# A state-space mixer kernel: low parts moved to VectorE, norms and residual to ScalarE, and a new head

**Trace summary.** One profiled execution on the slowest core, in us unless ns is written; L12 is line 12 of the kernel. 1 busy time (PEld: TensorE's weight loads), 2 busy tenths in 40 slices (PEclk: granted clock), 3 DMA queues, 4 the chain that ended last, 5 costly groups with the idle time before them and its releaser, 6 DMA issues. The chain is left out here.

```text
span 2938.0 us, 35813 instructions
## 1 busy us (share of the span) xinstructions
PE 2661.5 (91%) x11266; PEld 1883.1 (64%) x11266; DVE 1559.3 (53%) x2967; ACT 1043.2 (36%) x1927; POOL 1301.9 (44%) x1489
## 2 busy tenths in 40 slices
PE   8948999999949999999999999999999499999997
PEld 7945555555537777777777777777777355555554
DVE  6843222212137777977778877779876412222221
ACT  5621111111124555545555545545545011111111
POOL 2103544445424544445544445445554044544543
PEclk9657999999969999999999999999999599999998
DMA  7848999999820111101111001111000589999995
GB/s 238 264 129 285 329 330 331 326 311 334 271 68 1 44 47 45 47 4 45 47 47 45 31 18 47 47 45 47 15 34 33 196 267 327 334 324 337 337 335 154
DMA packets 145647, 478.43 MB, mean 163 GB/s; under 512 B 32647, under 2 KB 32903, under 8 KB 145175
## 3 DMA queue, kind: packets, MB, share of 16 engines
q1 hardware_dynamic: 102556, 368.16, 35.1%
q0 software_dynamic: 43008, 109.34, 14.2%
HBM read 401.65 MB, written 92.57 MB: 168 GB/s over the span
## 5 line engine op out<-in xcount | busy, mean ns | idle before, releaser
L1496 PE MATMUL c_chunk<-c_xt_hi,w_in_hi 128*128 128x512 f32 x1024 | 417.6, 408 | 2.3 <-DVE c_xt_lo L1198 1.4
L1497 PE MATMUL c_chunk<-c_xt_lo,w_in_hi 128*128 128x512 f32 x1024 | 409.9, 400 | 0.0
L1498 PE MATMUL c_chunk<-c_xt_hi,w_in_lo 128*128 128x512 f32 x1024 | 409.4, 400 | 0.0
L1216 DVE SCALAR_TENSOR_TENSOR c_temp<-c_xs,c_taps,c_temp 128x512 f32<-128x512 f32 x384 | 371.5, 970 | 28.9 <-ACT c_temp L1382 6.9
L1446 POOL TENSOR_TENSOR c_half_lo<-c_gated,c_half_hi 128x512 fp32r<-128x512 f32 x128 | 198.1, 1548 | 263.2 <-ACT c_half_hi L1344 263.2
L1480 POOL TENSOR_TENSOR c_half_lo<-c_gated,c_half_hi 128x512 fp32r<-128x512 f32 x128 | 166.2, 1298 | 179.8 <-ACT c_half_hi L1352 179.8
L1496 PEld LDWEIGHTS c_chunk<-c_xt_hi,w_in_hi 128*128 128x128 f32 x1024 | 196.1, 191 | 48.6 <-DVE c_xt_lo L1198 1.8
L1498 PEld LDWEIGHTS c_chunk<-c_xt_hi,w_in_lo 128*128 128x128 f32 x1024 | 195.6, 191 | 48.4
L1497 PEld LDWEIGHTS c_chunk<-c_xt_lo,w_in_hi 128*128 128x128 f32 x1024 | 196.3, 192 | 44.6
L1534 PE MATMUL c_out<-c_w_out_hi,c_half_hi 128*128 128x512 f32 x512 | 210.2, 410 | 13.5 <-ACT c_half_hi L1352 13.5
L1535 PE MATMUL c_out<-c_w_out_lo,c_half_hi 128*128 128x512 f32 x512 | 208.3, 407 | 0.0
(11 more groups left out here) (200 smaller groups left out, 5103.8 us busy)
## 6 DMA issues: line engine op xcount, KB each, us to landing
ma_w<-moe_w SPq DMA_DIRECT2D x192, 768.0 KB, 7.4
mb_w<-moe_w SPq DMA_DIRECT2D x192, 768.0 KB, 7.2
r_x<-x SPq DMA_DIRECT2D x16, 1024.0 KB, 5.4
x<-x SPq DMA_DIRECT2D x16, 1024.0 KB, 6.6
c_x<-x SPq DMA_DIRECT2D x16, 1024.0 KB, 5.5
x<-c_x POOLq DMA_DIRECT2D x16, 1024.0 KB, 4.8
out<-c_x POOLq DMA_DIRECT2D x16, 1024.0 KB, 4.8
w_stage<-w_in SPq DMA_DIRECT2D x16, 256.0 KB, 5.5
```

Source lines behind the costliest of these rows:

```text
L1216: conv = dve.scalar_tensor_tensor(out=t, in0=xs[m % 2][:, tap:tap + GW], scalar=taps[:, m, tap:tap + 1], in1=t, op0=ALU.mult, op1=ALU.add)
L1496: pe.matmul(bank, a[0], b[0], start=start, stop=False)
L1497: pe.matmul(bank, a[0], b[1], start=False, stop=False)
L1498: return pe.matmul(bank, a[1], b[0], start=False, stop=stop)
```

**Timings so far.**

- median time: 2939.7 us
- profiled execution: 2939.86 us, span 2938.0 us
- PE / DVE / ACT / POOL busy, whole span: 91% / 53% / 36% / 44%
- mixer, 1200 to 2000 us: PE / DVE / ACT / POOL busy: 751.0 / 639.8 / 412.4 / 395.9 us of 800
- granted clock there: 0.97
- head of the mixer: last expert operation on PE ends, first convolution: 820 us, 869.5 us

**Computes.**

```python
x = x + 0.5 * ffn(layernorm(x))      # 64 experts, top 8, each expert takes at most 128
x = x + mixer(layernorm(x))          # x: (2, 4096, 512)
x = x + 0.5 * ffn(layernorm(x))

def mixer(x):                        # d_inner 1024, dt_rank 32
    xz = einsum('bld,ed->ble', x, W_in);  xs, z = halves of xz
    xc = silu(causal_conv4(xs, conv_w) + conv_b)
    dt = einsum('ble,fe->blf', xc, W_x)[..., :32]
    a  = softplus(einsum('blr,er->ble', dt, W_dt) + b_dt)
    return einsum('ble,de->bld', xc * a * silu(z), W_out) + x
```

**Change tried.** The low parts of xc and y are made by VectorE. Both normalisations are ScalarE operations (scale rstd, bias minus mean times rstd), and the residual x + xn is one more, with scale rstd + 1; the short operands for them come from VectorE and GpSimd. The past columns are copied from xs by VectorE. The separate block before the first step is gone: the rows of step 0 are loaded first, VectorE normalises them, they are turned into four banks, the first input projection follows them part by part, and w_out comes in two halves through the x2t buffer and is parted inside the first step. The stores of a step's result are issued as soon as its statistics are made, and dt's high part is made one chunk earlier.

```diff
--- before.py
+++ after.py
...
         past = [sb(f"past{b}", [P, MC, PAST], F32) for b in range(2)]
         stats = sb("stats", [P, GT, 6], F32)
         mv, mv2 = (sb(f"mv{n}", [P, GT, 3], F32) for n in (1, 2))
+        neg_mean, neg_mean2 = (sb(f"neg_mean{n}", [P, GT], F32) for n in (1, 2))
         rstd, rstd2 = (sb(f"rstd{n}", [P, GT], F32) for n in (1, 2))
+        shift, shift2 = (sb(f"shift{n}", [P, GT], F32) for n in (1, 2))
+        rstd_one = sb("rstd_one", [P, GT], F32)
         router = Router(sb, "rt_", E)
         cnt = sb("cnt", [P, GT * P], BF16)
         rest = sb("rest", [P, PAIRS * P], BF16)
         x_in = [sem(f"x_in{b}") for b in range(2)]
 
 
-        with ExitStack() as prep:
-
-            flat = "p k n -> p (k n)"
-            half = MC // 2
-            parts = [slice(h * half, (h + 1) * half) for h in range(2)]
-            assert D == GW
-            landed = [prep.enter_context(nc.semaphore(f"p_landed{h}")) for h in range(2)]
-            small_in = prep.enter_context(nc.semaphore("p_small_in"))
-            hi_made = prep.enter_context(nc.semaphore("p_hi_made"))
-            block = prep.enter_context(nc.Block())
-
-            @block.sync
-            def _(sp):
-                for h, at in enumerate(parts):
-                    sp.dma_start(gated[:, at, :], w_out[:, at, :]).then_inc(landed[h], 16)
-                for dst, src in ((taps, conv_w), (conv_bias, conv_b), (dt_bias, b_dt)):
-                    sp.dma_start(dst[:], src).then_inc(small_in, 16)
-
-                for b in range(2):
-                    sp.dma_start(X[b][:, :, :], group(x1, b, 0)).then_inc(x_in[b], 16)
-                sp.wait_ge(small_in, 48)
-
-            @block.scalar
-            def _(act):
-                for h, at in enumerate(parts):
-                    act.wait_ge(landed[h], 16)
-                    act.activation(w_out_hi[:, at, :].rearrange(flat), gated[:, at, :].rearrange(flat),
-                                   ACT.Copy).then_inc(hi_made, 1)
-
-            @block.vector
-            def _(dve):
-                for b in range(2):
-                    dve.memset(past[b][:, :, :], 0.0)
-                for h, at in enumerate(parts):
-                    dve.wait_ge(hi_made, h + 1)
-                    dve.tensor_tensor(w_out_lo[:, at, :].rearrange(flat),
-                                      gated[:, at, :].rearrange(flat),
-                                      w_out_hi[:, at, :].rearrange(flat), ALU.subtract)
+        flat = "p k n -> p (k n)"
+        half = MC // 2
+        parts = [slice(h * half, (h + 1) * half) for h in range(2)]
+        stage = x2t
+        assert D == GW and half == KD
+        w_out_in = sem("w_out_in")
+        w_out_hi_made = sem("w_out_hi_made")
+        w_out_made = sem("w_out_made")
+        small_in = sem("small_in")
 
         chunk_ps = [psum(f"chunk{k}") for k in range(2)]
         dt_ps = psum("dt")
...
 
         var_made = sem("var_made")
         rstd_made = sem("rstd_made")
+        shift_made = sem("shift_made")
+        one_made = sem("one_made")
         xn_made = sem("xn_made")
-        res_made = sem("res_made")
         turned = sem("turned")
         xt_hi_made = sem("xt_hi_made")
         xt_made = sem("xt_made")
...
 
         @block.sync
         def _(sp):
+            def stage_w_out(h):
+
+                wait(sp, w_out_made, h)
+                sp.dma_start(stage[:, :, :], w_out[:, parts[h], :]).then_inc(w_out_in, 16)
+
+            sp.dma_start(X[0][:, :, :], group(x1, 0, 0)).then_inc(x_in[0], 16)
+            for dst, src in ((taps, conv_w), (conv_bias, conv_b), (dt_bias, b_dt)):
+                sp.dma_start(dst[:], src).then_inc(small_in, 16)
+            stage_w_out(0)
+            sp.dma_start(X[1][:, :, :], group(x1, 1, 0)).then_inc(x_in[1], 16)
+            stage_w_out(1)
+
             def store_counts(s, i, b):
                 sp.wait_ge(counts_read, s + 1)
                 sp.dma_start(count_rows(counts2, b, i), cnt[:, :].rearrange("q (j t) -> q j t", j=GT))\
...
         def norm1(dve, s, i, b):
 
             dve.wait_ge(x_in[b], i * 16 + 16)
-            row_stats(dve, X[b], stats, mv).then_inc(var_made, 1)
-            dve.drain()
+            row_stats(dve, X[b], stats, mv)
+            dve.tensor_scalar(neg_mean[:, :], mv[:, :, 0], -1.0, None, ALU.mult).then_inc(var_made, 1)
+
+        def one_more(dve, s):
             dve.wait_ge(rstd_made, s + 1)
-            normalise(dve, X[b], XN, mv, rstd).then_inc(xn_made, 1)
+            dve.tensor_scalar(rstd_one[:, :], rstd[:, :], 1.0, None, ALU.add).then_inc(one_made, 1)
+
+        def turn_bank(s, k):
+
+            return out_ps[k] if known(s) and s == 0 else turn_ps
 
         def low_xt(dve, s, k):
             dve.wait_ge(xt_hi_made, s * KD + k + 1)
-            dve.tensor_tensor(xt_lo[:, k, :], turn_ps[:, :], xt_hi[:, k, :], ALU.subtract)\
+            dve.tensor_tensor(xt_lo[:, k, :], turn_bank(s, k)[:, :], xt_hi[:, k, :], ALU.subtract)\
                .then_inc(xt_made, 1)
 
         @block.vector
         def _(dve):
             norm1(dve, 0, 0, 0)
+            for b in range(2):
+                dve.memset(past[b][:, :, :], 0.0)
+            one_more(dve, 0)
+            dve.wait_ge(rstd_made, 1)
+            normalise(dve, X[0], XN, mv, rstd).then_inc(xn_made, 1)
             for k in range(KD):
                 low_xt(dve, 0, k)
+            dve.wait_ge(small_in, 48)
+
+            def low_w_out(h):
+                dve.wait_ge(w_out_hi_made, h + 1)
+                dve.tensor_tensor(w_out_lo[:, parts[h], :].rearrange(flat), stage[:, :, :].rearrange(flat),
+                                  w_out_hi[:, parts[h], :].rearrange(flat), ALU.subtract)\
+                   .then_inc(w_out_made, 1)
 
             def take_past(c, m, b):
                 wait(dve, conv_made, c - 1)
...
                         in1=t, op0=ALU.mult, op1=ALU.add)
                     if tap < PAST - 1:
                         dve.drain()
+                    if tap == 0:
+                        dve.tensor_copy(past[b][:, m, :], xs[m % 2][:, GW:GW + PAST])
                 conv.then_inc(conv_made, 1)
                 if m + 2 < MC:
                     take_past(c + 2, m + 2, b)
+
+            def low_xc(c, m):
+                dve.wait_ge(xc_hi_made, c + 1)
+                dve.tensor_tensor(half_lo[m % 2][:, :], gated[:, m, :], half_hi[m % 2][:, :],
+                                  ALU.subtract).then_inc(xc_made, 1)
+
+            def low_y(v, m):
+                dve.wait_ge(y_hi_made, v + 1)
+                dve.tensor_tensor(half_lo[m % 2][:, :], gated[:, m, :], half_hi[m % 2][:, :],
+                                  ALU.subtract).then_inc(y_parts_made, 1)
 
             def cap(v, m):
                 dve.wait_ge(v_done, v + 1)
...
                         last = dve.tensor_tensor(X[pb][:, j, :], X[pb][:, j, :], out_ps[j][:, :], ALU.add)
                     last.then_inc(x2_made, 1)
                     dve.drain()
-                    row_stats(dve, X[pb], stats, mv2).then_inc(var2_made, 1)
+                    row_stats(dve, X[pb], stats, mv2)
+                    dve.tensor_scalar(neg_mean2[:, :], mv2[:, :, 0], -1.0, None, ALU.mult)\
+                       .then_inc(var2_made, 1)
                 if not over(s):
-                    convolve(s * MC, 0, b)
-                if not first(s):
-                    if over(s):
-                        dve.drain()
-                    else:
-                        wait(dve, turned, s * KD + KD)
-                    dve.wait_ge(rstd2_made, s)
-                    normalise(dve, X[pb], XN, mv2, rstd2).then_inc(xn2_made, 1)
-                if not over(s):
-                    for m in range(1, MC):
+                    for m in range(MC):
                         convolve(s * MC + m, m, b)
+                        if m >= 1:
+                            low_xc(s * MC + m - 1, m - 1)
+                        if first(s) and m == half:
+                            low_w_out(0)
                 if not early(s):
                     weigh(s - 2)
                 if not over(s):
+                    low_xc(s * MC + MC - 1, MC - 1)
+                    if first(s):
+                        low_w_out(1)
 
                     dve.wait_ge(dt_hi_made, s + 1)
                     rows = slice(R, 2 * R)
...
                        .then_inc(dt_made, 1)
                 nb = 1 - b
                 if not over(s + 1):
-
-                    if first(s):
-                        dve.wait_ge(turned, KD)
-                        dve.wait_ge(res_made, 1)
-                    else:
-                        dve.wait_ge(turned2, s * KD)
                     norm1(dve, s + 1, i + b, nb)
                 if not over(s):
                     v = s * MC
                     cap(v, 0)
                     cap(v + 1, 1)
+                    if not over(s + 1):
+                        one_more(dve, s + 1)
                     dve.wait_ge(gate_made, v + MC)
```

(109 more changed lines are left out.)

**Predicted.** TensorE was taken to set the pace in the mixer (busy 751 of 800 us), with VectorE the engine others wait for in the xs phase. 2939.7 - 10 (head) - 25 (steps) = 2905 us, range 2870 to 2938 us.

**Effect.** The edit saved 1.4% of the run time.

The changed kernel took 2892.46 us, the median of four runs (2888.48 to 2903.2), against 2939.31 us for the kernel before in the same comparison: ratio 0.9862, 95% interval 0.9833 to 0.9891. The ratio is not the quotient of the two medians, which lie 46.9 us or 1.6% apart; it puts the gain at 1.4%, some 40 us, and the two profiled executions differ by 46.1 us. The forecast was 2905 us, 2870 to 2938.

A forecast was written before the change was run, and what follows sets the result against it.

The forecast's parts named there:

- the two sums: Whole kernel: 10 us saved at the mixer's head and 25 us in its steps, from 2939.7 to 2905 us.
- the second sum: Steady steps: 20 us from shorter TensorE waits, plus 5 us from a clock that stays up with fewer stops.
- between two convolutions: Steady step: VectorE comes out 4 us ahead, mostly right after the statistics, where a normalisation stood between two convolutions.
- The head: Before step 0: rows about 6 us earlier, four turn banks some 5 us, w_out parting costs perhaps 1 us; together -10 us.
- The low parts: Steady step: sixteen cost VectorE 0.6 us each; GpSimd's absence returns 4 us in convolutions, 3 us or more in softplus products.
- The waits: TensorE in the steps: one wait goes, one shrinks, one stays; 20 us saved.
- The wait for GpSimd's low part: TensorE in the steps: this wait, 17.5 us, goes.
- The wait for xc's high part: TensorE in the steps: this wait, 8.8 us, shrinks.
- The wait for the x2t copy: TensorE in the steps: this wait, 17.6 us, stays, since ScalarE takes four norms in front of the copy.
- The clock: TensorE in the steps: with fewer stops the clock stays up, for another 5 us.
- The strongest way to slower: 16 steps: late low parts make TensorE wait 2 us more each, eating the head's gain; 2960 us; slower had chance 0.09.
- its first half: Steps, in the slower case: low parts stand in VectorE's order behind the next convolution and wait for ScalarE's high parts.

The follow-up runs named there:

- all six other kernels: Follow-ups, each the changed kernel with one thing put back or added: both low parts, both norms, spare GpSimd work, old head, each norm alone; ratios 0.9860 to 1.0014.

**Why the prediction was right, and where its reasons were wrong.**

The change made the kernel faster by 1.4% (ratio 0.9862, interval 0.9833 to 0.9891; medians 2939.31 and 2892.46 us); 2905 us had been forecast, with a range of 2870 to 2938 us. The direction and the range held, and the two sums came near (10 us at the head, 25 us in the steps). The reason given for the second sum did not hold, so its closeness is in part luck.

**Main cause.** About 28.5 of the roughly 40 us come from the steps, 1.9 us from each of 15, and they come from taking the norm of a step's result off VectorE. The forecast had the place, "between two convolutions", but put most of the time that VectorE would win down to GpSimd. The norm stood between the first two convolutions of the xs phase (the first half of the input projection, with the convolutions), where VectorE is already late: it has first added the output and made the statistics. Everything TensorE then waits for (high part, low part and x2t copy) follows those convolutions. With this one norm put back on VectorE and all else as changed, the mean step went from 87.02 to 89.20 us and the kernel took 2924.55 us, against 2892.46 us. With only the other norm, that of the next rows, put back, the step stayed at 87.02 us and the kernel took 2895.24 us, though that norm adds more to VectorE's busy time (2.9 us a step against 2.2 us). It stands in the z phase (the second half of the input projection, with the gate), where in the changed kernel VectorE waits 3.6 us a step for TensorE's dt projection; the norm, 2.9 us, fits into that wait. All that changed besides the norm of the result (low parts, the other norm, residual, past copies, dt's high part, stores) made the step 0.3 us longer in sum, 89.20 against 88.92 us. Of these only the low parts and the other norm were tried alone, and the norm of the result was not tried at another place of the xs phase.

**The head: right in the traces, not settled by the times.** Rows loaded first and four turn banks were put at 6 and 5 us saved, with 1 us lost to parting w_out in the first step. Counted from the last expert product, the statistics start 6.3 us earlier, and from there the first projection comes 6.6 us sooner. Put back to the old head, the stretch from the last expert product to the first projection is 43.3 us against 29.7 us. The saving is 13.5 us, the first steps give back 2.8 us, and 10.7 us are left; 10 us had been forecast. But the kernel with the old head took 2897.04 us, 4.6 us more than the changed one and with overlapping intervals, so the 10.7 us rest on one trace of each kernel.

**The low parts: this step failed.** It was forecast that they cost VectorE 0.6 us each and that GpSimd, gone from beside the convolutions and softplus products, gives back 7 us or more, which would bring VectorE 4 us ahead in each step. The durations moved that way (convolution operation 969 to 748 ns, softplus product 1318 to 692 ns; a low part costs 0.68 to 0.69 us). But a kernel with both low parts back on GpSimd, norms on ScalarE as changed, had convolution operations of 1003 ns and a mean step of 86.69 us, and took 2892.83 us: no loss at all. What the move saves VectorE and what it costs it nearly cancel (6.1 and 5.5 us in a step's convolutions). With the low parts back on GpSimd TensorE idled 5.3 us more in the 15 steps and did its products in 10.2 us less; most steps took 85.8 us against 85.6 us and the first of the 15 took 87.8 us against 85.0 us, but the five steps behind a jump of the loop took about 88 us against 89.5 to 90.5 us, which outweighs both. VectorE's busy time fell by 6.8 us a step with the whole change, against the 4 us forecast, but moving the low parts has no share in it: with them back on GpSimd it was another 0.6 us a step lower.

**Contention: real, but not the source.** With one spare GpSimd product added for each low part, while VectorE still made all of them, the step grew from 87.02 to 89.65 us and the time to 2938.18 us. VectorE operations with two operands in SBUF grew (748 to 829 ns, 683 to 811 ns), and the one that reads PSUM did not (681 and 676 ns). The Trainium skill's page "SBUF — State Buffer", section "SBUF: two separate sides", calls the port pair of the two engines an exclusive lock, which VectorE takes in a two-port mode or with two SBUF inputs; the trace agrees in which operations grew.

**The waits: all three wrong.** The wait for GpSimd's low part was to go. It changed its owner: 17.5 us for GpSimd before, 16.8 us for VectorE after. The wait for xc's high part was to shrink from 8.8 us and grew to 15.0 us, five waits of some 3 us, in the steps behind a loop jump. The wait for the x2t copy (ScalarE's copy of the turned result) was to stay, since ScalarE has four norms in front of it, and fell from 17.6 to 3.3 us. It follows the low parts, not the norms: with both low parts back on GpSimd it was 19.8 us, though ScalarE still made the norms, and with the norms back on VectorE it did not come back. What also fell, and was not named, is the dt projection's wait for the softplus operation, 12.5 to 2.9 us. It was 2.9 us in all six other kernels too, so neither the low parts nor the norms nor the head took it away. What is left (dt's high part one chunk earlier, the residual, the past copies, the stores) was not separated.

**The clock: named, and worth more than thought.** Of the 28.5 us, 15.6 us are idle time of TensorE and 12.9 us are the same 5722 products done faster, at a granted clock of 0.99 instead of 0.97. The forecast had 20 and 5 us. With the result's norm put back on VectorE, 20.8 us of idle time and 11.9 us of slower products came back together. In a step of that kernel with no loop jump ahead of it, the 10 us with the wait of 3.12 us had a granted clock of 0.66, between stretches at 1.00; in the changed kernel, where the wait is 1.12 us, the clock stayed at 1.00.

**The strongest way to slower** (2960 us: low parts in line behind a convolution, ScalarE burdened with norms, 2 us more wait in each step) did not come about. ScalarE's norms took 2.9 us together and delayed no more than 1.7 us of VectorE's convolution 3. But its first half shows in the numbers: behind the convolution the first low part is what TensorE waits for, 1.12 us in a step with no loop jump ahead of it.

**What to carry to other kernels.**

When several jobs leave a busy engine at once, ask of each where it stood: one norm of 2.2 us between the first two convolutions carried the steps' whole gain, and the other norm, in a phase where the engine has to wait anyway, carried none. Price a move between VectorE and GpSimd at both ends: the moved operation's own time against what GpSimd takes from its neighbours; here 5.5 us against 6.1 us in the phase that counts. Look at the products behind a wait of TensorE too: behind one of 3.12 us the clock was low for a while (twelve products took 2.4 us more), so shortening the wait was worth more than its length.

**What was not expected of the hardware.**

A very short VectorE operation can last until a GpSimd one ends. In the changed kernel rstd + 1, four columns, took 0.17 us at the head, where GpSimd was done, and 1.07 us in a steady step, where it began under a gate product of GpSimd and ended with it (timelines of VectorE and GpSimd):

```profile
838.81 0.17 DVE L1184 TENSOR_SCALAR c_rstd_one<-c_rstd 128x4 f32<-128x4 f32 x1 [1.12 <-POOL c_rstd L62]
...
1245.94 1.27 POOL L1522 TENSOR_TENSOR c_gated<-c_gated,c_silu_z 128x512 f32<-128x512 f32 x1 [0.81 <-ACT c_silu_z L1446]
...
1246.16 1.07 DVE L1184 TENSOR_SCALAR c_rstd_one<-c_rstd 128x4 f32<-128x4 f32 x1
```

The two end at 1247.21 and 1247.23 us. The Trainium skill's page "SBUF — State Buffer", in the same section, has the engine that comes second blocked for the whole instruction of the first, not slowed; this row agrees.

Five steps in the middle of the mixer, every second one, are longer than their neighbours (89.5 to 90.5 us against 85.6 us after the change, 90.0 to 91.7 us against 86.7 to 88.3 us before). There VectorE's x2 add starts late with nothing in the profile that it waits for, 3.26 us in this one:

```profile
1367.08 2.48 DVE L1277 TENSOR_TENSOR c_x<-c_x,c_out 128x512 f32<-128x512 f32 x4 [3.26 <-issue]
```

It happens where the loop over pairs of steps jumps back, five times in each of the eight profiles, and takes 2.5 to 3.5 us (2.6 to 2.8 us before, 3.3 to 3.5 us after). Its cause was not tried. And the expert stage ahead of the mixer, the same code in all kernels, ended between 806.0 and 820.2 us, so differences of 5 us between single profiles of this kernel mean nothing unless they lie inside one stretch.
